# Twelve added matmul steps on a constant mask, and a new order of steps, in an eight-core graph network kernel

## What was changed

A step of a new kind, `wm`, issues six matmuls with the float16 mask `m_ul` (128 x 256) as moving operand and its first 128 columns as stationary operand; no step reads the result. It waits for the four masks that GpSimd makes and for the readers of its bank, and signals nothing. The tensor list has twelve of them: six ahead of the first step, three behind it, one between `T.2.1` and `sc1.2.0`, two around `pv0.2.0`. The order of the steps, and in places the engine or the bank of a step, changes on all engines; the work outside `wm` stays the same.

```diff
@@ "sync" (the first line)
-        "ldx.0.1 ldx/0.0.0 ldt.0.1 ldx/1.0.0 ldw.0.0 ldx.0.2 ldw.1.0 ldw.2.0 lda.0.0 ldt.0.0 lda.0.1 ldr.0.0 ldx.0.3 "
+        "ldx/0.0.0 ldx.0.1 ldx/1.0.0 ldw.0.0 lda.0.1 ldw.1.0 ldw.2.0 ldx.0.2 lda.0.0 ldr.0.0 lda.0.2 ldx.0.3 ldw.3.0 "
...
@@ "tensor" (its beginning, and the lines of the later wm steps)
-        "T/0.0.0@01 T.0.1@23 u/0.0.0@4 T/1.0.0@01 hl/0.0.0@56 u.0.1@0 u/1.0.0@4 hl.0.1@12 hl/1.0.0@56 hr.0.0@34 A.0.0@5 "
-        "T.0.2@67 hs.0.0@12 hr.0.1@34 hs.0.1@01 A.0.1@6 u.0.2@7 cx.0.0@23 hl.0.2@01 cx.0.1@23 hr.0.2@01 T.1.0@23 A.0.2@7 "
+        "wm.0.1@0 wm.1.0@0 wm.0.3@0 wm.2.2@0 wm.1.2@0 wm.2.3@0 T/0.0.0@01 wm.1.3@2 wm.2.1@2 wm.0.0@2 T.0.1@23 u/0.0.0@4 "
+        "T/1.0.0@01 hl/0.0.0@56 u.0.1@0 u/1.0.0@4 hl.0.1@12 hl/1.0.0@56 hr.0.0@34 A.0.0@5 hs.0.0@67 T.0.2@23 hr.0.1@45 "
...
+        "sc0.2.0@3456 T.2.1@12 wm.1.1@7 sc1.2.0@3456 q.2.1@12 k.2.1@34 cx.1.3@56 v.2.0@01 T.2.2@45 v.2.1@67 sc1.2.1@0123 "
+        "q.2.2@45 sc0.2.1@0123 pv1.2.0@4 wm.0.2@5 k.2.2@01 pv0.2.0@2 wm.2.0@4 T.2.3@23 v.2.2@56 q.2.3@12 sc0.2.2@0347 "
...
@@ "vector", "gpsimd" (their beginnings)
-        "x0.0.1 x0/0.0.0 xa/0.0.0 xv/0.0.0 xa.0.1 x0/1.0.0 xs/0.0.0 xv.0.1 xa/1.0.0 xs.0.1 xv/1.0.0 xs/1.0.0 Tl/0.0.0 "
+        "x0/0.0.0 xa/0.0.0 x0.0.1 xa.0.1 xv.0.1 x0/1.0.0 xa/1.0.0 xs.0.1 xv/1.0.0 Tl/0.0.0 xs/1.0.0 sb1.2.1 wl.0.0 Tl.0.1 "
...
-        "xp/0.0.0 xp.0.1 xp/1.0.0 xp.0.2 hll.0.0 hrl.0.0 xp.0.3 am.0.0 hrl.0.1 am.0.1 cp.0.0 hll.0.2 cp.0.1 hrl.0.2 "
+        "xv/0.0.0 xp/0.0.0 xs/0.0.0 xp.0.1 xp/1.0.0 xp.0.2 hll.0.0 xp.0.3 am.0.0 hll.0.1 am.0.1 hrl.0.1 cv.0.0 cp.0.0 "
...
@@ def banks_before():
-            last[b] = tuple((reader, s, p) for reader in readers_of(kind, s))
+            last[b] = () if kind == "wm" else tuple((reader, s, p) for reader in readers_of(kind, s))
...
@@ def _(pe):
-                if kind == "T":
+                if kind == "wm":
+
+                    pe.wait_ge(masks_ready, 4)
+                    for _ in range(6):
+                        nc.tensor.matmul(dst[:, 0:2 * P], m_ul[:, 0, :], m_ul[:, :, :].rearrange("p k i -> p (k i)"),
+                                         start=True, stop=True)
+                elif kind == "T":
```

More of the change, by code:

```diff
@@ L339, in build @@
         done = {kind: sem(f"{kind}_done") for kind in TOTAL if kind not in (
-            "ldx", "lda", "ldt", "ldw", "ldb", "ldr", "tr00", "tr01", "tr02", "tr10", "tr11", "tr12", "tt", "st0", "st1")}
+            "wm", "ldx", "lda", "ldt", "ldw", "ldb", "ldr", "tr00", "tr01", "tr02", "tr10", "tr11", "tr12", "tt", "st0", "st1")}
         x_loaded = [[sem(f"x_loaded{p}_{g}") for g in range(J)] for p in range(PAIRS)]
```

## The program it belongs to

```python
h = jnp.maximum(_layernorm(x), 0.0)
x = x + _L0_gnn_ref(h, adj, ...)   # 2 layers: softmax(h h') * adj, three projections hl, hs, hr, mix, norm, relu
h = jnp.maximum(_layernorm(x), 0.0)
x = x + _L1_gnn_ref(h, adj, ...)   # 12 heads of attention, masked by adj
h = jnp.maximum(_layernorm(x), 0.0)
x = x + _L2_gnn_ref(h, adj, ...)   # 2 layers: m_left, m_right, exp(u) * adj, projection, norm, relu
h = jnp.maximum(_layernorm(x), 0.0)
x = x + _L3_gnn_ref(h, adj, ...)   # 12 heads of attention with adj as a bias, and an output projection
```

## Baseline

| what | value |
|---|---|
| time, median of 3 runs (lowest to highest) | 362.59 us (362.15 to 364.04) |
| the profiled execution's own time | 363.98 us |
| span of its slowest core, shown here; of all cores | 362.2 us; 355.7 to 362.2 us |
| busy: TensorE, its weight load, VectorE, ScalarE, GpSimd | 327.4, 242.1, 312.2, 241.6, 203.8 us |
| chain that ended last, by engine | TensorE 59%, VectorE 24%, DMA 4%, issue 4%, ScalarE 3%, GpSimd 3% |
| 0 to 10 us: busy TensorE, VectorE | 0.76, 3.20 us |
| 10 to 20 us: busy TensorE, VectorE | 9.31, 7.47 us |
| 20 to 30 us: busy TensorE, VectorE | 10.00, 9.83 us |
| 30 to 60 us: busy TensorE, VectorE | 29.02, 28.70 us |
| 120 to 130 us: busy TensorE, VectorE | 7.89, 9.37 us |

### Profiler output for the unedited kernel

The page is one execution under the profiler, slowest core; times in us unless marked ns, Lnnn a source line. Parts: engine busy times, 40 slices in busy tenths (PEclk is TensorE's granted clock), DMA queues, the critical chain, the costliest instruction groups (busy, mean ns, idle before and its releaser), DMA issues.

```text
span 362.2 us, 9314 instructions; the slowest of 8 cores (355.7 to 362.2 us)
## 1 busy us (share of the span) xinstructions
PE 327.4 (90%) x3584; PEld 242.1 (67%) x3584; DVE 312.2 (86%) x1018; ACT 241.6 (67%) x527; POOL 203.8 (56%) x199
## 2 busy tenths in 40 slices
PE   0999998999999798789999799999999988978885
PEld 0666566666668476667887678787787856766563
DVE  3799989997999999999988685768779999998873
ACT  2776576664365697989996627474464799989820
POOL 3028527266884769797747251513345679696650
PEclk9999999999999999999999999999999999989998
DMA  7995232022112217456947610010000026495983
GB/s 197 297 289 141 67 98 87 13 68 66 36 53 67 66 32 161 68 133 118 149 55 94 144 47 0 3 45 2 0 2 2 3 45 113 80 118 84 169 146 130
DMA packets 57645, 31.55 MB, mean 87 GB/s; under 512 B 51712, under 2 KB 54272, under 8 KB 57600
## 3 DMA queue, kind: packets, MB, share of 16 engines
q1 hardware_dynamic: 55152, 21.91, 31.5%
q10 hardware_dynamic: 2448, 9.05, 8.3%
HBM read 16.79 MB, written 1.57 MB: 51 GB/s over the span
## 4 chain that ended last, share of the span: by engine, by line
PE 59%; DVE 24%; DMA 4%; issue 4%; ACT 3%; POOL 3%; SPq 1%; DVEq 0%
PE psum L1148 17%; PE psum L1149 17%; PE psum L1150 17%; PE psum L1177 4%; DVE scores L937 4%; DMA eT<-e 3%; PE psum L1223 3%; DVE w_lo L659 2%; DVE work L791 2%; DVE hT L772 2%; DMA x_cur<-x 2%; DVE stats L672 1%; POOL e L638 1%; PE psum L1261 1%; DVE p_lo L659 1%
## 5 line engine op out<-in xcount | busy, mean ns | idle before, releaser
L1148 PE MATMUL psum<-w_hi,hT 128*128 128x384 f16 x264 | 87.4, 331 | 1.1 <-DVE work L791 0.8
L1149 PE MATMUL psum<-w_lo,hT 128*128 128x384 f16 x264 | 87.2, 330 | 0.0
L1150 PE MATMUL psum<-w_hi,hT 128*128 128x384 f16 x264 | 86.9, 329 | 0.0
L1148 PE MATMUL psum<-hT,w_hi 128*128 128x256 f16 x288 | 79.3, 275 | 1.2 <-DVE hT L772 1.0
L1149 PE MATMUL psum<-hT,w_hi 128*128 128x256 f16 x288 | 79.2, 275 | 0.0
L1150 PE MATMUL psum<-hT,w_lo 128*128 128x256 f16 x288 | 79.2, 275 | 0.0
L638 POOL TENSOR_TENSOR e<-scores,e 128x512 f16<-128x512 f32 x41 | 49.2, 1209 | 24.8 <-DVE e L708 13.3
L1116 ACT ACTIVATE scores<-scores,max_h 128x128 f32<-128x128 f32 x192 | 59.5, 389 | 0.2
L571 POOL TENSOR_TENSOR rstd<-sigma,power 128x2 f32<-128x2 f32 (+1 forms) x33 | 26.0, 789 | 33.0 <-DVE sigma L691 31.7
L1177 PE MATMUL psum<-ident,work 128*128 128x128 f32 x168 | 26.0, 290 | 14.3 <-ACT work L1006 12.1
L1148 PEld LDWEIGHTS psum<-w_hi,hT 128*128 128x128 f16 x264 | 26.1, 99 | 18.7 <-DVE work L791 2.0
(11 more groups left out here) (129 smaller groups left out, 868.4 us busy)
## 6 DMA issues: line engine op xcount, KB each, us to landing
stage_w<-weights ACTq DMA_DIRECT2D x13, 576.0 KB, 3.7
stage_w<-weights SPq DMA_DIRECT2D x6, 576.0 KB, 10.0
out<-work SPq DMA_DIRECT2D x8, 192.0 KB, 2.1
x_cur<-x SPq DMA_DIRECT2D x3, 384.0 KB, 8.3
row<-rows SPq DMA_DIRECT2D x1, 960.0 KB, 8.7
eT<-e SPq DMA_TRANSPOSE x48, 3.4
row<-rows SPq DMA_DIRECT2D x1, 576.0 KB, 11.8
row<-rows ACTq DMA_DIRECT2D x1, 576.0 KB, 5.8
```

Of the source, the lines that this page charges most:

```text
L1148: nc.tensor.matmul(dst, lhs[0], rhs[0], start=first, stop=False)
L1149: nc.tensor.matmul(dst, lhs[0], rhs[1], start=False, stop=False)
L1150: return nc.tensor.matmul(dst, lhs[1], rhs[0], start=False, stop=last)
```

## Expected

TensorE was taken to bound the kernel in most stretches, with VectorE close behind. The sum was 362.6 - 2.0 (earlier start) + 0.5 (VectorE waits) - 0.9 (new order) = 360.2 us, range 356.2 to 364.0 us.

## Timing with the edit

The kernel now needs 1.2% more time.

The change makes the kernel slower: 366.55 us (median of 4 runs, 365.49 to 368.62) against 362.82 us (median of 4, 362.15 to 364.04) in the same session, a ratio of 1.0118 with a 95% interval of 1.0089 to 1.0147.

What follows compares the result with a forecast made beforehand.

Steps and rivals of the forecast that it cites:

- The mask steps raise the clock early: Kernel start: six leading mask steps fill TensorE's pause, 3.05 to about 9.0 us, lifting its clock from 1.2 to 2.4 GHz.
- TensorE reaches its busy stretch 2 us earlier, of which 1.5 us stay: Start: slow work of 6.1 us takes 3 us, minus a push up to about 1 us; VectorE waits return 0.5 us.
- The new order gives 0.9 us: Whole kernel: the new order brings x's first graph earlier and may close some of TensorE's 35 us idle, gaining 0.9 us.
- The three later mask steps buy nothing: Later pauses, one of 1.93 us: matmuls afterwards already run at 2.4 GHz, so these steps cost at most about 1 us.
- The way to the other side: Added steps slow throughout, ending at 10.7 us, and later-layer waits give about 365 us; slower by over 0.5%: chance 0.14.

## Review

### Why the prediction was wrong

**The main cause.** Forecast was 360.2 us, faster; measured were 366.55 us, slower by 3.7 us. The new order of the steps costs it: without any mask step it took 368.65 against 363.97 us, 4.7 us more, while nine mask steps on the old order gained 1.3 us. VectorE is nearly full until 165 us, and the new order lets more of its elementwise steps in SBUF meet large GpSimd steps that read two tensors, beside which such a VectorE step takes up to 1.7 us longer. I call the added time a stretch. Until VectorE's first step on TensorE's result of layer 3, on a core at the high clock, stretches add up to 6.7 us before and 13.8 us after. Of the 7.1 us more, 1.5 us came out of VectorE's idle time (14.7 to 13.1 us) and some 2.2 us out of its steps' own time, and 3.4 us arrived as delay (165.2 to 168.6 us). That core of the kernel before was an early one, but with nine mask steps on the old order two cores at the high clock ended the step at 165.1 us with 6.8 us of stretches, so the order accounts for these 3.5 us.

With all large two-tensor steps taken off GpSimd in both orders (the new one still with its mask steps), stretches fell to 1.7 and 0 us, that step ended at 160.7 and 160.9 us, and the kernels took 355.21 and 355.48 us: no difference that can be measured. So the loss needs these GpSimd steps. That stretches carry it, and not the shorter waits for GpSimd in that pair, is argued from the durations and not shown alone. Some of the order's cost may also remain in that pair, as the mask steps, which gained 1.3 us on the old order, stand on one side only.

**What the slowest core adds.** The metric is the slowest core, and on the two profiled ones (362.2 and 366.9 us) only 1.7 us of the 4.7 us lie ahead of layer 3. Behind it TensorE waits longer for the DMA transposes of `e`: between 180 and 225 us 1.2 to 2.1 us on the eight cores before, and 1.2 to 1.6 us on six cores after, but 3.1 us on one, and on the slowest 1.2 us and besides a pause of 4.2 us ahead of a product that reads the transposed `e`. This part does not need GpSimd's steps: with them taken off, the wait is 0.7 to 3.0 us in the new order and absent in the old.

The stretches look like a lock and not like a split of bandwidth. The Trainium skill, SBUF — State Buffer, section "Who interferes with whom", states that VectorE and GpSimd share one pair of ports as an exclusive lock, held for the whole instruction by whichever started first, and that VectorE contends for it with a step that reads two tensors from SBUF (if the GpSimd step reads SBUF) or runs in a two-port mode. The trace agrees: a step on two numbers took 1.77 us beside a GpSimd step of 2.02 us, with both at their end within 0.1 us, and 0.15 us beside a fill of one column, and none of 185 steps that touch PSUM was stretched.

**"The mask steps raise the clock early" was right.** The six ahead run from 3.19 to 9.74 us (forecast 3.05 to about 9.0), and the first transposes take 0.49 instead of 0.87 us. The first rise is seen in the matmuls' distance alone (0.17 instead of 0.32 us between the starts of matmuls of 384 columns); the column of the granted clock shows 1.00 in both.

**"TensorE reaches its busy stretch 2 us earlier, of which 1.5 us stay" held.** With the nine first mask steps alone on the old order VectorE's first step of layer 1 on TensorE's result ended 1.5 us earlier in the median of eight cores (49.1 against 50.6 us), and that kernel was 1.3 us faster (362.67 against 363.97 us, ratio 0.9950 to 0.9992). The gain differs by core: against the one core whose clock had come up first in the kernel before it is at most 0.2 us. And five of eight cores lost the high clock again between 120 and 165 us, which the forecast did not have.

**"The new order gives 0.9 us" is the step that failed, in sign and size.** It had no row behind it. Alone, without a mask step, the new order took 368.65 against 363.97 us, 4.7 us slower. I had compared the lists only at the start, and had not looked at how long VectorE's steps take beside GpSimd's, although the kernel before has seven such stretches too, 7.0 us in all. With the new order at 4.7 us of loss and the start at 1.3 us of gain the sum is 3.4 us slower, near the 3.7 us measured.

**"The three later mask steps buy nothing" failed, on a small term.** I judged it by one core, which kept its clock there. Without them all eight cores fell to a mean granted clock of 0.92 between 120 and 165 us; with them one of eight fell, to 0.96. What it is worth in time lies within the intervals: the whole change has 1.0118 (1.0089 to 1.0147), the same order without any mask step 1.0129 (1.0086 to 1.0171).

**The way to the other side** named waits opened by the new order in later layers, at about 365 us. That the order would cost time was there, and waits in a later layer are part of what the slowest core lost (3.0 us behind the start of layer 3). But on cores at the high clock the loss lies ahead of layer 3, where VectorE's idle time shrank, and the mask steps, which it made slow throughout, ended at 9.74 us and not at 10.7 us.

**What stays open.** On the slowest core of the profile after TensorE stood 4.18 us, up to 210.33 us, ahead of a product that reads the transposed `e`,

```profile
210.33 0.19 PE L1148 MATMUL psum<-val,eT 128*128 128x33 f16 x1 [4.18 <-issue]
```

while core 0 had no such pause there. The DMA transposes of `e` took 4.0 us in the median on the slowest core after and 3.4 us on the slowest core before, and a load of rows of 576 KB was issued at 200.75 us, next to the last of them. Core 0 issued the same load at 200.74 us, and that the load delays the transposes was not tried.

When GpSimd only filled its low parts, the two orders stood 5.3 us apart (356.85 and 362.14 us), more than the 3.2 us by which VectorE's first step on TensorE's result of layer 3 differed on a core of each (162.5 and 165.7 us), so there too a part lies behind layer 3. Taking GpSimd's steps away also shortens the steps that wait for GpSimd; VectorE idles less in the new order and not more, which speaks against this as the cause, but the runs don't exclude a share of it. No run has the old lists of VectorE and GpSimd under the new order of the other engines, so it is not shown which engine's order makes the steps meet.

### What to carry to other kernels

Where VectorE is the full engine, compare the duration of each of its steps with the same step elsewhere in the trace: a step of 0.15 us that takes 1.8 us beside a GpSimd step with two tensors is time that no count of steps shows, and a reordering can double it. When two lists are ordered by hand, what can stand beside GpSimd's long two-tensor steps without a stretch, in these traces, is a VectorE step that touches PSUM, or statistics, a reduction or a reciprocal in SBUF; no run here tried an order made by this. A faster TensorE at the start is worth what the engines behind it can take: here 1.3 us of some 2 us. And one core is a poor yardstick: read the same step on all cores ahead of saying what a change moved.

### What the hardware showed unexpectedly

- The stretch goes by what is left of GpSimd's step and not by the size of VectorE's: two elements per partition took 1.77 us, 512 took 1.90 us, beside GpSimd steps of 2.02 and 1.65 us. On the slowest core after, a step on 12 numbers per partition took 3.06 us (0.11 us elsewhere) beside GpSimd steps that follow each other at 331 us.
- The kind of VectorE step decides: beside large two-tensor GpSimd steps, 15 of 15 elementwise steps in SBUF were stretched, and 0 of 47 statistics, reductions, reciprocals and fills in SBUF.
- Fills hold VectorE up as well, if shortly: in the old order with GpSimd's low parts as fills, a mask step of VectorE (`sb1`, one tensor in SBUF and a scalar) was 0.64 us longer beside a fill that took 0.7 us.
- Eight cores that run the same program differ by their clock and by more: in the profile before, spans go from 355.7 us (mean granted clock 0.999) to 362.2 us (0.991), but another core at 0.999 took 359.0 us. The early core's matmuls were at the fast pace from 14.0 us on, the other one's from some 17 us on.
